# Statistics of the layer-0 output made by ScalarE's summing outputs instead of by VectorE's bn_stats

### What does this kernel compute?

```python
def _gn(v, G=32, eps=1e-5):
    B_, C_, H_, W_ = v.shape
    g = v.reshape(B_, G, C_ // G, H_, W_)
    m = jnp.mean(g, axis=(2, 3, 4), keepdims=True)
    s = jnp.var(g, axis=(2, 3, 4), keepdims=True)
    return ((g - m) / jnp.sqrt(s + eps)).reshape(v.shape)

# _mamba, the body of _L0_conv_ref
xz = xn @ W_in.T
xin, z = jnp.split(xz, 2, axis=-1)
...
delta = jax.nn.softplus(dt @ W_dt.T + b_dt)
...
def step(h, xs):
    d_t, B_t, C_t, u_t = xs
    dA = jnp.exp(d_t[..., None] * A)
    h = dA * h + (d_t * u_t)[..., None] * B_t[:, None, :]
    y = jnp.einsum('bdn,bn->bd', h, C_t)
    return (h, y)
...
y = y * jax.nn.silu(z)
return y @ W_out.T

# --- layer 0 ---
x = x + _L0_conv_ref(_gn(x), ...)
# --- layer 1 ---
x = x + _L1_conv_ref(_gn(x), ...)
```

### What does the change do?

The statistics of tiles 0 to 30 are made by ScalarE. Its copy of x1 also sums the row (`accum_out`); two column-sized copies scale that sum to the mean and to minus the mean; a square of x1 minus that mean, summed, gives the third number of a (count, mean, squares) triple. The counts are set once by a memset. The last tile's statistics still come from `bn_stats`, but read the projection in PSUM instead of the copy, and the copy of that tile now waits until they are done. `bn_aggr` reads 99 numbers a row instead of 192.

```diff
-        stats1 = sb("stats1", [P, NT, 6])
+        stats1 = sb("stats1", [P, 3 * (NT - 1) + 6])
+        total, shift = sb("total", [P, 2]), sb("shift", [P, 2])
...
+            def keep_and_sum_x1(n):
+                act.wait_ge(s_o, n + 1)
+                since(act, s_shift, 2 * (n - 1))
+                A(xr[ring(n)[0]], wk[:, 0, :], ACT.Copy, accum_out=total[:, n % 2:n % 2 + 1]).then_inc(s_res, 1)
+
+            def stats_of_x1(n):
+
+                act.wait_ge(s_res, n + 1)
+                since(act, s_st1, n - 1)
+                A(stats1[:, 3 * n + 1:3 * n + 2], total[:, n % 2:n % 2 + 1], ACT.Copy, scale=1.0 / L).then_inc(s_shift, 1)
+                A(shift[:, n % 2:n % 2 + 1], total[:, n % 2:n % 2 + 1], ACT.Copy, scale=-1.0 / L).then_inc(s_shift, 1)
+                act.wait_ge(s_shift, 2 * n + 2)
+                since(act, s_st1, n)
+
+                act.wait_ge(s_xn, min(n + 4, NT))
+                A(ln, xr[ring(n)[0]], ACT.Square, bias=shift[:, n % 2:n % 2 + 1],
+                  accum_out=stats1[:, 3 * n + 2:3 * n + 3]).then_inc(s_st1, 1)
...
                     if p == 1 and real(i - 1):
-                        keep_x1(i - 1)
+                        keep_and_sum_x1(i - 1)
+                        stats_of_x1(i - 1)
...
             def between():
+
+                act.wait_ge(s_st1, NT)
                 keep_x1(NT - 1)
...
+                V.memset(stats1[:, 0:3 * (NT - 1)], float(L))
...
-            def stats_of_x1(n):
-                dve.wait_ge(s_res, n + 1)
-                V.bn_stats(stats1[:, n, :], xr[ring(n)[0]]).then_inc(s_st1, 1)
+            def stats_of_last_x1():
+                dve.wait_ge(s_o, NT)
+                V.bn_stats(stats1[:, 3 * (NT - 1):], wk[:, 0, :]).then_inc(s_st1, 1)
...
-                if real(i - 1):
-                    stats_of_x1(i - 1)
...
-                stats_of_x1(NT - 1)
+                dve.wait_ge(s_st1, NT - 1)
+                stats_of_last_x1()
                 dve.wait_ge(s_st1, NT)
-                V.bn_aggr(mv1[:, :], stats1[:, :, :]).then_inc(s_mv1, 1)
+                V.bn_aggr(mv1[:, :], stats1[:, :]).then_inc(s_mv1, 1)
```

More of the change, by code:

```diff
@@ L223, in mamba_sdf_kernel @@
         s_yg, s_o, s_res = sem("s_gated"), sem("s_projected"), sem("s_residual")
+        s_total, s_shift = sem("s_x1_summed"), sem("s_x1_mean")
         s_f1, s_f1l = sem("s_f1"), sem("s_f1_leaky")
```

### Where does the old version spend its time?

How to read it: one execution, slowest core, us unless ns; L and a number is a source line. 1 busy time by engine, 2 the same in 40 slices (tenths; PEclk the granted TensorE clock), 3 DMA queues, 4 the chain that set the end, 5 groups by cost and what they waited for, 6 DMA issues and landing times. The chain is left out here.

```text
span 2215.4 us, 29961 instructions; the slowest of 8 cores (2202.8 to 2215.4 us)
## 1 busy us (share of the span) xinstructions
PE 1721.0 (78%) x10652; PEld 512.9 (23%) x10652; DVE 1947.6 (88%) x1650; ACT 1569.7 (71%) x2319; POOL 1610.4 (73%) x430
## 2 busy tenths in 40 slices
PE   1777778777787777777788777787775599999997
PEld 1222222222222222222222222222221112121121
DVE  4169999999999999999999999999999687777773
ACT  0357767767677777776776777777765289999997
POOL 2069999999999999999999999999999400000000
PEclk9979888888988988888888988888886799999998
DMA  6346666666655566666665556666664311000001
GB/s 202 90 103 145 156 152 140 159 146 150 151 139 139 139 153 153 146 155 146 150 152 144 140 134 149 153 154 145 153 144 104 115 26 30 12 12 12 12 12 16
DMA packets 146948, 261.98 MB, mean 118 GB/s; under 512 B 21648, under 2 KB 22512, under 8 KB 146800
## 3 DMA queue, kind: packets, MB, share of 16 engines
q1 hardware_dynamic: 142080, 253.84, 47.4%
q0 software_dynamic: 3280, 5.24, 1.7%
q10 hardware_dynamic: 1440, 0.99, 0.2%
HBM read 211.75 MB, written 48.23 MB: 117 GB/s over the span
## 5 line engine op out<-in xcount | busy, mean ns | idle before, releaser
L960 POOL TENSOR_TENSOR arena<-arena 128x2048 f32<-128x2048 f32 x255 | 1059.9, 4174 | 49.6 <-DVE arena L1106 39.5
L1115 DVE TENSOR_TENSOR_SCAN arena<-ps,carried,arena 128x512 f32<-128x512 f32 x512 | 612.6, 1257 | 13.1 <-ACT ps L828 13.1
L1106 DVE TENSOR_TENSOR_SCAN arena<-arena,carried,ps 128x512 f32<-128x512 f32 x512 | 612.1, 1256 | 0.0
L828 ACT ACTIVATE ps<-arena,a_neg 128x512 f32<-128x512 f32 x512 | 346.6, 690 | 374.5 <-DVE arena L1106 374.5
L972 POOL TENSOR_TENSOR arena<-arena 128x2048 f32<-128x2048 f32 x128 | 534.2, 4173 | 92.8 <-DMA arena<-b_d 92.8
L1205 DVE SCALAR_TENSOR_TENSOR arena<-arena,neg_p 128x2048 f32<-128x2048 f32 x128 | 299.2, 2350 | 95.2 <-PE ps L662 95.2
L533 PE MATMUL ps<-arena,sel 128*32 128x512 f32 x2048 | 281.1, 648 | 117.9 <-POOL arena L960 62.8
L987 POOL DMA_DIRECT2D out<-arena x16 | 13.9, 868 | 456.3 <-ACT arena L916 456.3
L819 ACT ACTIVATE arena<-arena,a_neg 128x512 f32<-128x512 f32 x512 | 326.2, 709 | 6.6 <-DMA arena<-delta_d 6.2
L1086 DVE TENSOR_TENSOR ps<-ps,arena 128x1024 f32<-128x1024 f32 x256 | 299.0, 1212 | 13.1 <-DMA arena<-du_d 10.2
L905 ACT ACTIVATE arena<-ps,b2t 128x1024 f32<-128x1024 f32 x256 | 273.3, 1131 | 23.3 <-PE ps L662 22.8
(11 more groups left out here) (142 smaller groups left out, 1542.4 us busy)
## 6 DMA issues: line engine op xcount, KB each, us to landing
arena<-delta_d SPq DMA_DIRECT2D x256, 256.0 KB, 5.9
arena<-du_d SPq DMA_DIRECT2D x256, 256.0 KB, 4.9
arena<-c_d SPq DMA_DIRECT2D x256, 128.0 KB, 4.4
delta_d<-arena SPq DMA_DIRECT2D x32, 512.0 KB, 4.2
du_d<-arena SPq DMA_DIRECT2D x32, 512.0 KB, 5.0
arena<-b_d SPq DMA_DIRECT2D x256, 64.0 KB, 5.0
arena<-in_x SPq DMA_DIRECT2D x16, 512.0 KB, 25.1
xr<-in_x SPq DMA_DIRECT2D x32, 256.0 KB, 3.1
```

The lines of the kernel that those rows point to most:

```text
L828: A(four[:, e, :], drep[:, 4 * half + e, :], ACT.Exp, scale=a_neg[:, 4 * half + e, g:g + 1]).then_inc(s_dAo, 1)
L960: nc.gpsimd.tensor_tensor(hc[at % CR], H[at % HR], c, ALU.mult).then_inc(s_ch, 1)
L1106: V.tensor_tensor_scan(H[2 * at % HR][:, e, :], dA[at % DR][:, e, :], four[:, e, :], carried[:, m, e:e + 1], ALU.mult, ALU.add).then_inc(s ...
L1115: V.tensor_tensor_scan(H[(2 * at + 1) % HR][:, e, :], four[:, e, :], dBu[at % BR][:, e, :], carried[:, m, e:e + 1], ALU.mult, ALU.add).the ...
```

### What were the times without the change?

| | |
|---|---|
| time, median of 3 runs | 2268.58 us (2220.0 to 2276.64) |
| the profiled execution's own time | 2217.21 us |
| its span, slowest core | 2215.4 us |
| VectorE (DVE) busy | 1947.6 us, 88% |
| GpSimd (POOL) busy | 1610.4 us, 73% |
| ScalarE (ACT) busy | 1569.7 us, 71% |
| TensorE (PE) busy | 1721.0 us, 78% |
| layer 0, from the first to the last of 32 tiles | about 145 to 1748 us |
| one tile in the middle of layer 0 | (1721.5 - 258.6) / 29 = 50.4 us |
| bn_stats of x1, each | 664 ns (median of 32) |

### What was expected?

VectorE, busy 596.81 of 600 us, was taken to bound layer 0. 18.3 us (bn_stats) plus 1.1 us (end of layer 0) made 19.4 us, 0.9%, off 2268.6 us: 2249 us, range 2194 to 2264.

### Did it help?

New time over old: 1.0044, so close to no change.

| | before | after |
|---|---|---|
| time, median of 7 runs | 2220.0 us | 2230.53 us |
| ratio after / before | | 1.0044, 95% interval 1.0029 to 1.0059 |
| span of the profiled slowest core | 2215.4 us (core 7) | 2226.4 us (core 1) |
| spans of the eight cores | 2202.8 to 2215.4 us | 2204.5 to 2226.4 us |

The change is 0.4% slower; 0.9% faster was forecast. Some executions have one die of the chip disturbed and take some per cent longer; the medians contain them, the ratios do not, which is why a median here and there does not fit its ratio.

What follows compares the result with a forecast made beforehand.

Steps and rivals of the forecast that it cites:

- all on the path: VectorE, layer 0: the removed bn_stats holds the next scan back 0.59 us a tile; 31 tiles save 18.3 us in full.
- ScalarE's added work fits into its idle time: ScalarE, per tile: sum, two column-sized operations and a square, 1.5 to 2.5 us, within 3.68 us idle before an activation.
- it costs nothing: ScalarE's added statistics work, 1.5 to 2.5 us a tile, was claimed to add no time to the kernel.
- The way to slower that was named, a late ScalarE: Summing activations cost ScalarE 6 to 8 us a tile, odd decays late, scans wait 1 us more: 2300 us; over 2% slower 0.05.
- GpSimd has slack for a tile shorter by 0.59 us: GpSimd, layer 0: busy 588.26 of 600 us, about 1.0 us slack a tile, should keep pace; otherwise about half the gain.
- the end of layer 0 saves 1.1 us: End of layer 0: the copy leaves the chain (0.63 us), the aggregate reads 99 numbers instead of 192 (some 0.5 us less).
- two times of the kernel before: Starting times for the forecast: median 2268.6 us gives 2249 us; lowest run 2220.0 us would give 2201.

### Why was the prediction wrong?

The main cause: in every tile the removed bn_stats had covered a wait for TensorE. B is an input of the recurrence; TensorE spreads it over the partitions by a product, and VectorE multiplies by that. With the bn_stats gone, VectorE waited 31.6 us for this product on the slowest core, against 2.9 us before, and these 28.7 us are more than the 18.3 us that the bn_stats were worth.

- The prediction took the removed bn_stats, 0.59 us in each of 31 tiles, as 18.3 us "all on the path". This step failed. The 0.59 us and the 31 tiles are right, but a second chain ended 0.2 us ahead of VectorE: from the even scans over ScalarE's decays, table load and silu to TensorE's z and the product of B. It takes 9.83 us at TensorE's full clock; VectorE took 9.99 us before and would take 9.4 to 9.5 us now. So a tile keeps 0.1 to 0.2 us of the 0.59 at full clock, and loses over 1 us where TensorE is granted half of it (wait 2.02 us). That this chain is the cause was shown by making it 0.85 us shorter in the changed kernel, by two swaps in the order (ScalarE makes the silu of z ahead of that of the convolution, TensorE the product of B ahead of z): the waits for B fell to 4.5 us on a core, and the ratio to the kernel before was 0.9918 (0.9886 to 0.9951) instead of 1.0044. The same swaps in the kernel before gave 0.9999 (0.9963 to 1.0035). And with all work kept and only the bn_stats moved ahead of the even scans, where it covers no wait, the kernel was slower: 1.0039 (1.0003 to 1.0076).
- What led to it: VectorE was 99.5% busy, and an engine with almost no idle time was taken for the only limit but GpSimd. Busy time does not show a chain that arrives just ahead of need. It shows in the timeline of the kernel before, as the distance from TensorE's last product (ending at 1021.49) to the multiply that reads it (starting at 1021.65).
- That ScalarE's added work fits into its idle time held. It was estimated at 1.5 to 2.5 us a tile and measured 1.28 us, with 2.40 us of idle time left before the next decay. That it costs nothing is shown only within bounds: with VectorE's bn_stats put back beside ScalarE's sums the ratio was 1.0021 (0.9998 to 1.0044), so the sums cost between nothing and 0.5%. The way to slower that was named, a late ScalarE, is not what happened: in the tiles looked at, the second chain's z began 7.89 us after the first even scan, against 7.87 before.
- That GpSimd has slack for a tile shorter by 0.59 us was not put to the full test. With the shorter chain a tile took 50.0 to 50.1 us, 0.4 to 0.5 us less than before, and GpSimd, busy 593.54 of 600 us, kept pace.
- That the end of layer 0 saves 1.1 us held: 2.38 us became 1.34 us.
- The measured 2230.5 us lies inside the stated range of 2194 to 2264 us, but that is no merit of the reasoning: the range was laid around two times of the kernel before, 2268.6 and 2220.0 us, and the forecast was a gain.

An account of the slowest cores, from the second to the second-last tile: 1464.8 us before and 1483.6 us after, 18.8 us more for 29 tiles. Saved are 29 x 0.59 = 17.1 us. Idle time of VectorE is up by 31.0 us, from 13.7 to 44.7: 25.7 us of it are waits for B (2.2 became 27.9) and 5.3 us are longer waits at a second multiply, that of delta by u, which needs ScalarE's copy of other products of TensorE (8.0 became 13.3). That makes 13.9 of the 18.8 us. For most of the other 4.9 us there is an estimate: VectorE waited 59 times in these tiles instead of 19, and an instruction of VectorE that need not wait starts about 0.09 us before the end of the one ahead of it (at 1026.07 against 1026.16 on core 0), which makes 3.6 us. The spans, 2215.4 and 2226.4 us, differ by only 11.0 us, mainly because the stretch before the second tile was 8.9 us shorter on core 1; it differs by several us from core to core in both kernels.

How much of it is TensorE's clock can be read from two cores of one execution. On the core that met the lower clock in every third tile the waits for B were 31.6 us and the span 2226.4 us; on one that met it in no tile between the first and the last they were 15.4 us and 2204.5 us. The second multiply adds to it, 31.8 against 24.4 us. Eight cores run and the slowest counts, so the time is that of a core in the bad rhythm: in the five executions of the changed kernel that took 2225.7 to 2232.3 us the slowest core had a mean granted clock of 0.891 or 0.892, and the cores at 0.901 and above took 2193.7 to 2214.3 us. Why it settles into every third tile was not tested: three tiles there take 50.6 + 50.6 + 52.4 us, over and over. That the long wait itself sets the phase of the next meeting is my guess.

### What carries over to other kernels?

Before taking work from a full engine, look what its next instruction after that place waits for, and how long before its start that input was ready: the smaller of that distance and the removed time is about what can be gained there. A small operation in front of a tight input is nearly free, and the same operation elsewhere is not; so remove it together with a shortening of the chain that it covered, and expect the next chain to show soon (here both together brought 0.4 to 0.5 of the 0.59 us a tile, of which the swaps alone may account for about 0.2). A chain that runs over TensorE should be given room for its lower clock, and the slowest core decides, not the median one.

### What did the runs show of the hardware?

- Where in a tile TensorE's granted clock falls can differ between cores that run one program in one execution. Between the first and the last tile, cores 1 and 4 met the lower level in front of the product of B in 10 of 30 tiles (told by waits of 2.0 us and more), five others in 3 to 6, and core 0 in none; in the kernel before, each core in at most one. Two matmuls of 128x512 float32 there took 1.88 us instead of 1.10. The Trainium skill says in "TensorE: Matmul & The Clock Gate", "Part 1: The HAM clock gate", that the monitor behind the clock is free-running and does not start anew with the kernel. The differences between the cores fit that and do not prove it, as the cores also reached their first tile at different times, 83.1 to 87.4 us.
- A summing activation appears as two instructions in the trace: the activation (0.58 us for the copy of 128x512, against 0.57 without a sum) and a read of the accumulator of 0.19 us.
- The aggregate's time went with its input: 1.02 us for 192 numbers a row, 0.60 us for 99.
- Silu started 1.30 us after the start of its table load (1.28 us long). The Trainium skill in "ScalarE: Activation LUTs", "What ACT_TABLE_LOAD costs", gives 1283 ns for the load, which agrees, and a drain of about 1380 ns on top, for which these rows have no room; the measurement decides.
